# Second node pass of a four-layer graph network: VectorE's statistics chains and Newton steps interleaved, a zero row for nodes without edges, the last normalisation on ScalarE alone

**Profile.** How to read it: one execution, slowest core, us unless ns; L and a number is a source line. 1 busy time by engine, 2 the same in 40 slices (tenths; PEclk the granted TensorE clock), 3 DMA queues, 4 the chain that set the end, 5 groups by cost and what they waited for, 6 DMA issues and landing times. The chain is left out here.

```text
span 6174.1 us, 87417 instructions
## 1 busy us (share of the span) xinstructions
PE 4241.2 (69%) x17850; PEld 2779.3 (45%) x17850; DVE 4751.7 (77%) x16435; ACT 2890.5 (47%) x6695; POOL 4174.2 (68%) x4121
## 2 busy tenths in 40 slices
PE   5569776435988866475454777777487777588885
PEld 3347454223766645364332444444354444244443
DVE  7868786884777767697676988888698888487776
ACT  1246375432433335465444666666344444344443
POOL 3767365664777767575664777777677777577775
PEclk8789998557999988798656877778555555698886
DMA  2542345995444437555886777777544444233332
GB/s 69 151 87 66 56 139 128 317 322 124 146 136 142 140 91 245 166 169 158 258 286 209 265 261 270 260 262 268 212 136 135 139 131 121 80 111 107 110 108 65
DMA packets 791356, 1026.01 MB, mean 166 GB/s; under 512 B 365679, under 2 KB 584347, under 8 KB 778476
## 3 DMA queue, kind: packets, MB, share of 16 engines
q1 hardware_dynamic: 608588, 674.13, 34.5%
q0 software_dynamic: 169856, 348.27, 18.8%
q10 hardware_dynamic: 12576, 0.20, 0.1%
HBM read 622.92 MB, written 480.53 MB: 179 GB/s over the span
## 5 line engine op out<-in xcount | busy, mean ns | idle before, releaser
L1583 PE MATMUL l_acc<-l_x,l_same 128*128 128x256 f32 x1200 | 406.7, 499 | 294.0 <-DMA l_x<-a_rows,l_at 91.2
L2042 PE MATMUL n_prod<-wg,n_xT 128*128 128x264 f32 x1568 | 598.7, 518 | 0.0
L1521 POOL DMA_INDIRECT l_x<-h_rows,l_at x400 | 425.6, 1064 | 198.3 <-issue 110.9
L1921 POOL DMA_INDIRECT n_more<-sum_rows,n_at x392 | 427.5, 1091 | 137.6 <-issue 116.5
L754 PE MATMUL so_rank<-so_hot,ltri 128*128 128x256 bf16 x800 | 267.8, 335 | 341.0 <-DVE so_hot L652 335.6
L1583 PEld LDWEIGHTS l_acc<-l_x,l_same 128*128 128x128 f32 x1200 | 286.9, 251 | 388.7 <-issue 102.1
L1942 POOL TENSOR_SCALAR n_y<-n_x,n_deviation,n_root 128x256 f32<-128x256 f32 x392 | 298.3, 769 | 143.5 <-DVE n_x L1902 129.2
L2042 PEld LDWEIGHTS n_prod<-wg,n_xT 128*128 128x128 f32 x1568 | 342.6, 242 | 111.1 <-issue 32.6
L2008 ACT ACTIVATE n_rec<-n_more,n_off,n_root 128x256 f32<-128x256 f32 x392 | 203.5, 590 | 320.8 <-DVE n_deviation L1826 320.8
L782 POOL DMA_INDIRECT s_sorted<-so_rows,so_at x200 | 204.6, 1023 | 190.1 <-DVE so_at L713 128.5
L612 ACT ACTIVATE n_y<-n_x,n_off,n_rs 128x256 f32<-128x256 f32 x392 | 203.1, 589 | 244.8 <-DVE n_off L604 244.8
(11 more groups left out here) (451 smaller groups left out, 14484.5 us busy)
## 6 DMA issues: line engine op xcount, KB each, us to landing
x_rows<-n_rec SPq DMA_DIRECT2D x98, 1056.0 KB
h_rows<-l_h SPq DMA_DIRECT2D x100, 512.0 KB
l_old<-h_rows SPq DMA_DIRECT2D x100, 512.0 KB
n_x<-x_in SPq DMA_DIRECT2D x98, 512.0 KB
a_rows<-n_y SPq DMA_DIRECT2D x98, 512.0 KB, 4.7
n_x<-a_rows SPq DMA_DIRECT2D x98, 512.0 KB
x_rows<-n_x SPq DMA_DIRECT2D x98, 512.0 KB
out<-n_y SPq DMA_DIRECT2D x98, 512.0 KB, 3.9
```

The costliest lines, as they stand in the source:

```text
L1521: pool.indirect_dma_start(x[:, u, k, :], None, table[:, :], bass.IndirectOffsetOnAxis(ap=at[:, u, k:k + 1], axis=0), bounds_check=rows - 1 ...
L1583: last = pe.matmul(acc[:, t.slot(accs), k, :], same[:, t.slot(4), k, :], x[:, t.slot(4), k, :], start=True, stop=True)
L1921: pool.indirect_dma_start(more[:, v, k, :], None, c.sum_dram[:, :], bass.IndirectOffsetOnAxis(ap=at[:, v, k:k + 1], axis=0), bounds_check= ...
L2042: last = pe.matmul(prod[:, k, 0:HALF], xT[:, t.slot(2), f, k * P:(k + 1) * P], c.wg[:, f, :], start=False, stop=(f == 1))
```

**Starting point.**

| what | value |
|---|---|
| time, median of three | 6180.39 us |
| time of the profiled execution | 6175.78 us |
| span of its trace | 6174.1 us |
| VectorE busy in the whole span | 4751.7 us (77%) |
| GpSimd busy | 4174.2 us (68%) |
| ScalarE busy | 2890.5 us (47%) |
| TensorE busy | 4241.2 us (69%) |
| the second node pass | from about 3326 us (first memset) to about 4404 us (last store issued) |

**Task.**

```python
x = _layernorm(x + L0(x, ...))
x = _layernorm(x + L1(x, edge_weight, src, dst))      # second node pass: this sum and norm (A)
x = _layernorm(x + L2(x, ...))                        # its dense part, and the answer for nodes without edges (B)
x = _layernorm(x + L3(x, ...))                        # a node without edges gets 0 here, so: normalised AGAIN

# L2: h = x @ W; for a node without incoming edges only its own loop counts, so
out = relu(h + bias)
out = out / max(sqrt(sum(out * out)), 1e-12)          # NORM
```

**Modification.**

- VectorE: `statistics` is split. The sums, the batch statistics and the aggregations of A and B become stages of their own; the three Newton instructions and the last step (`shifts`) too; they are put between each other, and `squares` is cut in halves. `sums` and `sum_up` now stand first in a turn, and `shifts` near its end.
- The multiply by `there` with one instruction per block becomes one addition over 1024 elements. For that, indices at or above `EP` are clamped to `EP`, a row of zeros is written at `sum_dram[EP]`, and the bounds check lets it through. The memset of `more` goes.
- The second normalisation (`out`), of which VectorE had block 0, ScalarE blocks 1 and 2 and GpSimd block 3, is now all ScalarE's.
- The lags of B grow by one turn (`TO_B` 9 to 10), as do those of `out`, `twice` and the two stores.

```diff
                 sp.dma_start(c.place_dram.rearrange("(h p l) -> p h l", h=2, p=P), counter.place[:, :, :]).then_inc(s("placed_all"), 16)
-                sp.wait_ge(s("placed_all"), 16)
+                sp.dma_start(c.sum_dram[EP:EP + 1, :], counter.zeros[0:1, :]).then_inc(s("placed_all"), 16)
+                sp.wait_ge(s("placed_all"), 32)
...
-        TO_NORM, TO_B = 6, 9
+        TO_NORM, TO_B = 6, 10
...
-            weave(sp, [stage(0, load), stage(8, store_x2), stage(14, store_x3), stage(15, store_y)])
+            weave(sp, [stage(0, load), stage(8, store_x2), stage(15, store_x3), stage(16, store_y)])
...
-            def newton_roots(t):
+            def product_of_roots(t):
 
                 dve.wait_ge(s("scaled"), t.g + 1)
-                u, v = t.slot(2), t.slot(4)
-                dve.tensor_tensor(work[:, :, :], value[:, u, :, :], root[:, v, :, :], ALU.mult).then_inc(s("newton"), 1)
+                dve.tensor_tensor(work[:, :, :], value[:, t.slot(2), :, :], root[:, t.slot(4), :, :], ALU.mult).then_inc(s("newton"), 1)
+
+            def half_of_roots(t):
                 dve.wait_ge(s("newton"), 3 * t.g + 1)
-                dve.scalar_tensor_tensor(out=work[:, :, :], in0=work[:, :, :], scalar=-0.5, in1=root[:, v, :, :],
+                dve.scalar_tensor_tensor(out=work[:, :, :], in0=work[:, :, :], scalar=-0.5, in1=root[:, t.slot(4), :, :],
                                          op0=ALU.mult, op1=ALU.mult).then_inc(s("newton"), 1)
+
+            def better_roots(t):
+                v = t.slot(4)
                 dve.wait_ge(s("newton"), 3 * t.g + 2)
                 dve.scalar_tensor_tensor(out=root[:, v, :, :], in0=work[:, :, :], scalar=1.5, in1=root[:, v, :, :],
                                          op0=ALU.add, op1=ALU.mult).then_inc(s("newton"), 1)
+
+            def shifts(t):
...
-            def measure(t):
+            def sums(t):
                 v = t.slot(4)
                 dve.wait_ge(loaded[v], 16 * (t.turn(4) + 1))
                 dve.wait_ge(got[v], 16 * K4 * (t.turn(4) + 1))
-                for k in range(K4):
-                    last = dve.scalar_tensor_tensor(out=more[:, v, k, :], in0=more[:, v, k, :],
-                                                    scalar=there[:, bass.ds(t.g * K4 + k, 1)], in1=x[:, v, k, :],
-                                                    op0=ALU.mult, op1=ALU.add)
-                last.then_inc(s("summed"), 1)
-                dve.wait_ge(s("summed"), t.g + 1)
-                if not t.early(1):
-                    dve.wait_ge(s("a_var"), t.g)
-                dve.sem_inc(s("held"), 1)
-                statistics(t, more[:, v], stats_a, A, "a", 0)
-
-            def squares(t):
-
-                u = t.slot(2)
-                dve.wait_ge(s("prod_read"), 2 * t.g + 2)
-                dve.wait_ge(s("values"), t.g + TO_NORM - 1)
-                if not t.early(1):
-                    dve.wait_ge(s("squares"), t.g)
-                dve.sem_inc(s("held"), 1)
-                for k in range(K4):
-                    own = rec[:, t.slot(8), k, HALF:HALF + D]
-                    last = dve.scalar_tensor_tensor(out=square[:, k, :], in0=own, scalar=0.0, in1=own, op0=ALU.max, op1=ALU.mult,
-                                                    accum_out=raw[:, u, NORM, k, 1:2])
-                last.then_inc(s("squares"), 1)
...
+            def measure_a(t):
+                dve.wait_ge(s("summed"), t.g + 1)
+                if not t.early(1):
+                    dve.wait_ge(s("a_var"), t.g)
+                dve.sem_inc(s("held"), 1)
+                for k in range(K4):
+                    last = dve.bn_stats(stats_a[:, k, :], more[:, t.slot(4), k, :])
+                last.then_inc(s("a_stats"), 1)
+
+            def measure_b(t):
                 dve.wait_ge(s("z"), t.g + 1)
                 if not t.early(1):
                     dve.wait_ge(s("b_var"), t.g)
                 dve.sem_inc(s("held"), 1)
-                statistics(t, x3[:, v], stats_b, B, "b", TO_B)
-
-            def out(t):
-                q, v = t.off + TO_B, t.slot(4)
-                dve.wait_ge(s("shift"), t.g + TO_B + 1)
-                dve.tensor_scalar(x3[:, v, 0, :], x3[:, v, 0, :], root[:, q % 4, B, 0:1], off[:, q % 2, B, 0:1],
-                                  ALU.mult, ALU.add).then_inc(s("x3_dve"), 1)
+                for k in range(K4):
+                    last = dve.bn_stats(stats_b[:, k, :], x3[:, t.slot(4), k, :])
+                last.then_inc(s("b_stats"), 1)
+
+            def variance_a(t):
+                dve.wait_ge(s("a_stats"), t.g + 1)
+                if not t.early(2):
+                    dve.wait_ge(s("shift"), t.g - 1)
+                dve.sem_inc(s("held"), 1)
+                for k in range(K4):
+                    last = dve.bn_aggr(raw[:, t.slot(2), A, k, :], stats_a[:, k, :])
+                last.then_inc(s("a_var"), 1)
+
+            def variance_b(t):
+                dve.wait_ge(s("b_stats"), t.g + 1)
+                dve.wait_ge(s("shift"), t.g + TO_B - 1)
+                dve.sem_inc(s("held"), 1)
+                for k in range(K4):
+                    last = dve.bn_aggr(raw[:, t.slot(2), B, k, :], stats_b[:, k, :])
+                last.then_inc(s("b_var"), 1)
+
+            def squares(t, ks):
+
+                u = t.slot(2)
+                if ks[0] == 0:
+                    dve.wait_ge(s("prod_read"), 2 * t.g + 2)
+                    dve.wait_ge(s("values"), t.g + TO_NORM - 1)
+                    if not t.early(1):
+                        dve.wait_ge(s("squares"), t.g)
+                    dve.sem_inc(s("held"), 1)
+                for k in ks:
+                    own = rec[:, t.slot(8), k, HALF:HALF + D]
+                    last = dve.scalar_tensor_tensor(out=square[:, k, :], in0=own, scalar=0.0, in1=own, op0=ALU.max, op1=ALU.mult,
+                                                    accum_out=raw[:, u, NORM, k, 1:2])
+                if ks[-1] == K4 - 1:
+                    last.then_inc(s("squares"), 1)
             dve.memset(raw[:, :, :, :, :], 1.0).then_inc(s("begun"), 1)
             for row, least in ((A, LN_EPS), (B, LN_EPS), (NORM, NORM_EPS2), (AGAIN, LN_EPS ** 2)):
                 dve.memset(guard[:, row, :], least).then_inc(s("begun"), 1)
             dve.wait_ge(s("begun"), 5)
-            dve.tensor_scalar(there[:, :], c.node_place[:, :, :].rearrange("p g k -> p (g k)"), EP, None, ALU.is_lt).then_inc(s("there"), 1)
-            dve.wait_ge(s("there"), 1)
-            weave(dve, [roots(4, newton_roots), roots(3, values), stage(11, sum_up), stage(8, squares), stage(2, measure), stage(13, out)])
+            places = c.node_place[:, :, :].rearrange("p g k -> p (g k)")
...
+            dve.tensor_scalar(places, places, float(EP), None, ALU.min).then_inc(s("there"), 1)
+            weave(dve, [stage(2, sums), stage(12, sum_up), roots(3, values), stage(2, measure_a), roots(4, product_of_roots),
+                        stage(12, measure_b), roots(4, half_of_roots), stage(8, lambda t: squares(t, (0, 1))), roots(4, better_roots),
+                        stage(8, lambda t: squares(t, (2, 3))), roots(4, shifts), stage(2, variance_a), stage(12, variance_b)])
...
-                                            bounds_check=EP - 1, oob_is_err=False).then_inc(got[v], 16)
-
-            def out(t):
-                q, v = t.off + TO_B, t.slot(4)
-                pool.wait_ge(s("shift"), t.g + TO_B + 1)
-                pool.sem_inc(s("held_x3"), 1)
-                pool.tensor_scalar(x3[:, v, 3, :], x3[:, v, 3, :], root[:, q % 4, B, 3:4], off[:, q % 2, B, 3:4],
-                                   ALU.mult, ALU.add).then_inc(s("x3_pool"), 1)
+                                            bounds_check=EP, oob_is_err=False).then_inc(got[v], 16)
 
             def twice(t):
                 v, q = t.slot(4), (t.off + TO_B) % 4
-                pool.wait_ge(s("x3_dve"), t.g + 1)
-                pool.sem_inc(s("held_y"), 1)
-                pool.wait_ge(s("x3_act"), t.g + 1)
-                pool.sem_inc(s("held_y"), 1)
-                pool.wait_ge(s("x3_pool"), t.g + 1)
+                pool.wait_ge(s("x3"), t.g + 1)
...
-            pool.memset(more[:, :, :, :], 0.0).then_inc(s("cleared"), 1)
-            pool.wait_ge(s("cleared"), 1)
-            weave(pool, [stage(1, gather), stage(14, twice), stage(13, out)])
+            weave(pool, [stage(1, gather), stage(15, twice)])
...
-                for k in range(1, 3):
+                for k in range(K4):
                     last = act.activation(x3[:, v, k, :], x3[:, v, k, :], ACT.Identity, bias=off[:, q % 2, B, k:k + 1],
                                           scale=root[:, q % 4, B, k:k + 1])
-                last.then_inc(s("x3_act"), 1)
+                last.then_inc(s("x3"), 1)
             weave(act, [stage(0, places), stage(6, copy), stage(4, apply), stage(7, lambda t: own_h(t, 0)), stage(10, positive),
```

(53 more changed lines are left out.)

**Estimate beforehand.** VectorE was taken to bound the second node pass at 10.35 us a turn. Expecting 9.5 us, it counted 0.85 us times 98, 83 us, plus about 4 us from the memset, less some ramp: 6095 us, between 6055 and 6185 us.

**Effect.** The edit cost 1.2% of the run time.

The changed kernel takes 6251.63 us, the median of three runs (6246.31 to 6265.19), against 6180.39 us before: the ratio is 1.0125, with a 95% interval from 1.0105 to 1.0144. It is slower by 1.25%, where 1.4% faster was forecast. The profiled execution has a span of 6249.9 us, 75.8 us more than before. Of this, 72.5 us lie in the second node pass: from the first gather to the end of the last `y` it lasts 1144.7 us (3323.8 to 4468.6 us), where it was 1072.2 us (3330.8 to 4403.0 us). The loss is not spread evenly: up to the 17th start of `n_deviation`, the last instruction of the shifts, the pass takes 33.5 us more (180.9 against 147.4 us), over the next 80 turns 33.9 us more, and behind them 5.2 us more.

The account below looks back on a forecast made before the run.

Parts of the forecast that it names:

- What VectorE saves: Second node pass, VectorE's turn: 0.45 us from the sum, 0.38 us normalisation block, 0.9 us hidden waits; alone about 8.7 us.
- The ring through ScalarE's roots: Second node pass: shifts to ScalarE's roots 5.1 us, then 4 us of VectorE work to the next shifts; about 9.1 us.
- The gather's deadline: Second node pass: the gather, now also fetching missing rows, must land before the turn's first stage; no size given.
- The rival that was named: Second node pass: one address serves missing rows serially, gather late, VectorE waits; 11 us a turn, 6245 us; slower: chance 0.15.
- The load of DMA: Second node pass: fetched missing rows add 0.3 MB to 2.75 MB a turn; DMA share 0.71 becomes about 0.9 at 9.2 us.
- The length of a turn: Second node pass before the change: 10.35 us from one end of the shifts to the next, over 98 turns.

Follow-up runs that it names:

- the fastest kernel: The changed kernel with sums, statistics and aggregation of A moved behind the shifts and missing rows not fetched: 6017.8 us, ratio 0.9757 to the kernel before.

**Why the prediction was wrong.**

**The direction was wrong: faster by 85 us was forecast (6095 us), slower by 71 us was measured (6251.6 against 6180.4 us).** The main cause is the place of the sums at the head of VectorE's turn. There they need the gather of L1's rows sooner than it lands, and the added fetch made it land later still. With the sums, statistics and aggregation of A moved behind the shifts, and nothing else altered, the kernel took 6129.6 us, a ratio to before of 0.9934 against 1.0125. In each of three pairs of kernels the same move was worth 1.9 to 2.4% of the time (ratios to before): with one zero row 0.9934 against 1.0125, with 512 zero rows 0.9808 against 1.0041, with no fetch at all 0.9757 against 1.0000. The fetch adds its part: at the head it costs 1.25 points, 0.84 of them because all missing rows come from one address (512 rows of zeros in place of one: 6197.6 us). Neither alone makes the loss of 1.25%: the fetch in the old order costs 0.31%, and the new order without the fetch (a kernel whose answers for the missing rows are wrong, made for its time) is level with before. Together they do.

**What VectorE saves: right in the sum, with its work undersized.** The prediction took 0.45 us for the sum, 0.38 us for the block of the last normalisation and 0.9 us for own waits that are hidden, 1.7 us a turn. With the sums late and no fetch the turn fell from 10.78 to 8.98 us, 1.8 us. VectorE's waits for its own last results fell as said, from about 1.1 to 0.2 us a turn (3500 to 4200 us), and its busy time by more than said, from 9.3 to 7.9 us; about 0.8 us a turn of other waits ahead of the sum for B offset the difference, so the close agreement of the sum is in part luck. The gain was there, about 150 us in all (6017.8 against 6172.3 us); in the changed kernel the place of the sums and the fetch gave it back.

**The ring through ScalarE's roots: right in kind, too long.** The prediction held that a turn can't be shorter than 9.1 us, 5.1 us from the shifts to the roots and 4 us of VectorE's work from the product to the next shifts. In a turn of the kernel with the sums at the head and no fetch these 4 us were 3.1 us (product at 3804.64, `n_deviation` at 3807.74), and single turns of 8.1 to 8.6 us occur in every kernel of the new order. This term did not decide. My estimate for the ring is then 8.2 us (5.1 and 3.1); most turns of the fastest kernel take 8.2 to 8.6 us, but that the ring holds them there was not tested.

**The gather's deadline: the step that failed.** The prediction said that the gather must land before the first stage of the turn and then went on with 9.5 us a turn, without adding up that path. It runs over two turns. In the changed kernel the shifts release ScalarE's `apply`, which frees the slot (2.3 us until its end, 3821.28 to 3823.55); GpSimd begins 0.9 us later and takes 4.0 us from its first to its fourth issue; the sum could start 7.1 us after the start of the fourth; and from the sums to the next shifts VectorE works 7.2 to 7.6 us. This adds up to 21.4 to 21.8 us for two turns, 10.7 to 10.9 us each, before what the loop's closing turns add; 11.20 us was the mean. In the old order the shifts came early in the turn and the sums 5.3 us behind them, so the same path had two turns and 5.3 us. The kernel before shows it from the shifts at 3801.81 over the gather's fourth issue to the multiply that needs it:

```profile
3801.81 0.15 DVE L1826 TENSOR_TENSOR n_deviation<-n_value,n_root 128x4 f32<-128x4 f32 x1
...
3809.59 1.00 POOL L1921 DMA_INDIRECT n_more<-sum_rows,n_at  x1 [0.30 <-issue]
...
3828.16 1.67 DVE L1862 SCALAR_TENSOR_TENSOR n_more<-n_more,n_there,n_x 128x256 f32<-128x256 f32 x4
```

That is 26.4 us. The path takes 7.8 us of them to the fourth issue, and even a landing of 7.1 us would leave some 11 us; VectorE waited 0.0 us for it. With the shifts near the end of the turn and the sums at its head it has two turns less the 7.4 us of work between them. With the sums behind the shifts it has two whole turns again. The Trainium skill, in its page "Perfetto Trace Analysis", section "DMA Instruction — SWDGE (GPSIMD)", says that the time shown for such an instruction ends when its descriptors are made and not when the data are there. The trace agrees: the fourth issue lasts 1.00 us, and the sum that needs it starts 7.07 us after its start.

**The rival that was named: its number came out partly by luck, its reason held in part.** It said that reading all missing rows from one address would make the gather late and give 11 us a turn and 6245 us. 11.20 us and 6251.6 us were measured. Yet the rival reckoned from a turn of 10.35 us, 0.65 us less than its 11; in the trace the turn grew by 0.42 us, from 10.78 to 11.20 us, which over 98 turns is 41 us and not 65. The rest of the 72.5 us that the pass lost lies mostly in its start (33.5 us), where turns of the same kind stand and where the move of the sums took back 29 us (180.9 to 151.8 us). And with 512 addresses the kernel in the new order was still slower than before (1.0041), and with no fetch at all VectorE still waited 2.0 us a turn at the head (137.7 us in 68 turns, 100.3 us of them for the gather). One address lengthened a wait that the order had made.

**The load of DMA: too small for one address.** The share was forecast to be 0.9 at 9.2 us a turn, 8.3 us of DMA work, with the added rows at the price of the others. That holds for 512 zero rows: with the sums late the share was 0.91 at 9.31 us, 8.5 us. With the one address that the change has, it was 9.1 us a turn (0.81 at 11.20 us in the changed kernel, 0.90 at 10.11 us with the sums late, 3500 to 4200 us), so that, by my estimate, 9.5 us a turn would have asked for a share of 0.96.

**The length of a turn was read from one pair of turns.** 10.35 us stood in the prediction; the mean is 10.78 us, since ordinary turns take 10.3 to 10.7 us and one in eight is longer by about 2.8 us (below). That is 0.4 us a turn on the side of before.

**What to carry to other kernels.**

When a stage is moved forward in an engine's static order, add up the path that feeds it, over as many turns as it takes, as one adds up the engine's own work: who frees the buffer, when the issue can begin, the landing under load, and the work until the next release. An engine that is nearly full and waits for nothing in the profile can hide a deadline with a few us of slack, which a better-packed order then spends. With the sums late and 512 zero rows the kernel takes 6048.7 us, 1.9% less than before, with nothing left out. If missing rows are replaced by a fetched row of zeros, give them many rows of zeros and not one: in the late order that alone was worth 1.3% of the whole kernel, and it costs 512 KB of memory.

**What the runs showed of the hardware.**

- Many reads of one row are slow. For about the same bytes the gather's packets took 4.9 us of all 16 engines per MB from one zero row and 3.2 us from 512 (22.7% for 32.26 MB against 15.7% for 34.09 MB in 700 us). The Trainium skill, in "DMA: Bandwidth & Descriptors", section "Latency and other measured facts", tells of rates that halve when rows lie at large power-of-two pitches, and takes aliasing of memory channels for the reason as an inference. Whether reads of one address are slow for the same reason no run here shows.
- The landing is longer inside the pass than at its start. With the sums at the head, the first gather was used 2.8 us after the start of its fourth issue without the fetch and 4.6 us after it with one zero row (3327.81 to 3332.40 us); in the middle of the pass, beside the other transfers, 4.6 us and 7.1 us were seen, and 5.3 us with 512 zero rows. That the other transfers are the cause was not tested by itself.
- One turn in eight, where the unrolled loop closes, is longer: about 13.2 us against 10.5 us before, and 13.2 against 8.2 to 8.6 us in the fastest kernel. VectorE's pause there has no releaser in the trace ("issue"; 18.4 us in 7 times before; in the fastest kernel such pauses ahead of `sum_up` come to 36.8 us in 11 times). With the zero row fetched in the old order this turn took about 15.2 us while the others stayed at 10.3 to 10.7 us: that is all of the 14.3 us that the 80 middle turns lost. No run tested the cause.
- GpSimd's instruction for one block of the normalisation that is applied AGAIN (128x256) took 773 ns in the mean before and 631 ns in the changed kernel, where VectorE idles more; with the sums late and no fetch it took 749 ns. VectorE's busy time does not explain it by itself: with the sums late and one zero row it took 810 ns with VectorE busy 571.6 of 700 us, and before 773 ns with VectorE busy 606.9. The cause stays open.
